# Second attention of a hybrid layer stack: row softmax of a tile, two operations per kind joined into one

**Trace summary.** One profiled execution on the slowest core, in us unless ns is written; L12 is line 12 of the kernel. 1 busy time (PEld: TensorE's weight loads), 2 busy tenths in 40 slices (PEclk: granted clock), 3 DMA queues, 4 the chain that ended last, 5 costly groups with the idle time before them and its releaser, 6 DMA issues. The chain is left out here.

```text
span 2167.7 us, 48347 instructions
## 1 busy us (share of the span) xinstructions
PE 1895.0 (87%) x19420; PEld 1672.3 (77%) x19420; DVE 1167.9 (54%) x3012; ACT 800.5 (37%) x1402; POOL 860.6 (40%) x670
## 2 busy tenths in 40 slices
PE   6988878629999999958998998988982999999998
PEld 4766656429999999955865865865761899999998
DVE  4777777524455444525466566466472544455443
ACT  2332323114555444522322332332230544555443
POOL 2223434355555665521101311321303465555564
PEclk9999999759999999977997997997995899999999
DMA  9500101133445444351000000000101444444542
GB/s 366 214 12 22 36 32 41 40 135 93 126 112 131 131 130 105 84 120 45 3 1 20 27 16 20 27 16 20 42 10 51 146 126 104 120 114 129 131 119 25
DMA packets 108586, 175.72 MB, mean 81 GB/s; under 512 B 13824, under 2 KB 89088, under 8 KB 106368
## 3 DMA queue, kind: packets, MB, share of 16 engines
q1 hardware_dynamic: 79232, 135.32, 18.6%
q0 software_dynamic: 29184, 38.03, 9.3%
HBM read 104.31 MB, written 69.01 MB: 80 GB/s over the span
## 5 line engine op out<-in xcount | busy, mean ns | idle before, releaser
L1010 ACT ACTIVATE g_e_h<-psum,expert_b 128x640 f32<-128x640 f32 x128 | 101.9, 796 | 226.1 <-PE psum L965 226.1
L1010 ACT ACTIVATE f_e_h<-psum,expert_b 128x640 f32<-128x640 f32 x128 | 101.9, 796 | 225.6 <-PE psum L965 225.6
L980 PE MATMUL psum<-g_e_w_high,g_e_hT_low 128*128 128x256 f32 x640 | 179.2, 280 | 0.0
L978 PE MATMUL psum<-g_e_w_high,g_e_hT_high 128*128 128x256 f32 x640 | 179.1, 280 | 0.0
L979 PE MATMUL psum<-g_e_w_low,g_e_hT_high 128*128 128x256 f32 x640 | 179.1, 280 | 0.0
L980 PE MATMUL psum<-f_e_w_high,f_e_hT_low 128*128 128x256 f32 x640 | 179.1, 280 | 0.0
L978 PE MATMUL psum<-f_e_w_high,f_e_hT_high 128*128 128x256 f32 x640 | 179.1, 280 | 0.0
L979 PE MATMUL psum<-f_e_w_low,f_e_hT_high 128*128 128x256 f32 x640 | 179.1, 280 | 0.0
L963 PE MATMUL psum<-g_e_tokT_high,g_e_w_high 128*128 128x320 f32 x512 | 163.4, 319 | 1.5 <-issue 1.5
L963 PE MATMUL psum<-f_e_tokT_high,f_e_w_high 128*128 128x320 f32 x512 | 163.1, 319 | 1.5 <-DVE f_e_tokT_low L1041 1.5
L964 PE MATMUL psum<-g_e_tokT_low,g_e_w_high 128*128 128x320 f32 x512 | 159.4, 311 | 0.0
(11 more groups left out here) (286 smaller groups left out, 5162.2 us busy)
## 6 DMA issues: line engine op xcount, KB each, us to landing
expert_w<-in_w SPq DMA_DIRECT2D x64, 1024.0 KB, 7.9
slots_dram<-a_zero SPq DMA_DIRECT2D x2, 10400.0 KB, 47.3
f_e_tok<-slots_dram SPq DMA_DIRECT2D x16, 650.0 KB, 9.3
g_e_tok<-slots_dram SPq DMA_DIRECT2D x16, 650.0 KB, 9.1
x_tokens_a<-in_x SPq DMA_DIRECT2D x4, 1024.0 KB, 10.2
x_middle<-x_tokens_a SPq DMA_DIRECT2D x8, 512.0 KB, 3.2
out<-x_tokens_b SPq DMA_DIRECT2D x8, 512.0 KB, 2.9
x_tokens_b<-x_middle SPq DMA_DIRECT2D x3, 1024.0 KB, 11.1
```

The lines of the kernel that those rows point to most:

```text
L978: pe.matmul(out, high, w2_high[:, v, c, :], start=(c == 0), stop=False)
L980: ins = pe.matmul(out, low, w2_high[:, v, c, :], start=False, stop=(c == KF - 1))
L1010: act.activation(h[:, c % RING, :].rearrange("p (a b) -> p a b", a=2), psum[:, 2 * (c % 2):2 * (c % 2) + 2, 0:HALF], ACT.Gelu, bias=b1b[:, ...
```

**Timings so far.**

| | before |
|---|---|
| median of 3 runs | 2168.61 us (2167.8 to 2169.21) |
| profiled execution | 2169.47 us, span 2167.7 us |
| PE (TensorE matmul) busy | 1895.0 us, 87% |
| DVE (VectorE) busy | 1167.9 us, 54% |
| ACT (ScalarE) busy | 800.5 us, 37% |
| POOL (GpSimd) busy | 860.6 us, 40% |

**Reference program.**

```python
b, n, d = hidden_states.shape                      # 4, 1024, 256
h, m = (HEADS, NUM_LANDMARKS)                      # 16, 64
q_l = q.reshape(b, h, m, l, dh).mean(axis=3)
k_l = k.reshape(b, h, m, l, dh).mean(axis=3)
sim1 = jnp.einsum('bhid,bhjd->bhij', q, k_l)
...
attn1 = jax.nn.softmax(sim1, axis=-1)
attn2_inv = _moore_penrose_pinv(attn2, PINV_ITERS)
out = attn1 @ (attn2_inv @ (attn3 @ v))
```

**Patch.** The maximum, the subtraction and the exponential of a tile each become one operation over both banks (1024 elements per partition in place of twice 512). The maximum waits until both banks are written. The scores of the next tile wait for the whole subtraction; before, each bank waited for its own. ScalarE's copy `oT`, which stood between the two exponentials, now stands behind the one. The semaphores count tiles instead of halves.

```diff
@@ scalar engine, rows @@
-                    def exponentials(half):
-                        if step < BT:
-                            act.wait_ge(S["s1_shifted"], 2 * (BT * b + step) + half + 1)
-                            at_least(act, S["e1T_psum"], 2 * (BT * b + max(step - 1, 0)))
-                            act.activation(e1[:, step % 2, 8 * half:8 * half + 8, :], s1[:, half, :, :], ACT.Exp, scale=SIM1).then_inc(S["e1_ready"], 1)
-                    exponentials(0)
+                    if step < BT:
+                        act.wait_ge(S["s1_shifted"], BT * b + step + 1)
+                        at_least(act, S["e1T_psum"], 2 * (BT * b + max(step - 1, 0)))
+                        act.activation(e1[:, step % 2, :, :].rearrange("p (a h) j -> p a h j", a=2), s1[:, :, :, :], ACT.Exp, scale=SIM1).then_inc(S["e1_ready"], 1)
                     if 0 <= step - 2 < BT:
                         i = BT * b + step - 2
                         act.wait_ge(S["oT_psum"], i + 1)
                         at_least(act, S["y_psum"], i)
                         act.activation(oT[:, :, :], bank[5][:, 0:256].rearrange("p (k t) -> p k t", k=KD), ACT.Copy).then_inc(S["oT_ready"], 1)
-                    exponentials(1)
                     if 0 <= step - 1 < BT:
@@ tensor engine, pairs @@
-                            at_least(pe, S["s1_shifted"], 2 * BT * b)
+                            at_least(pe, S["s1_shifted"], BT * b)
@@ tensor engine, rows @@
                         for half in range(2):
-                            at_least(pe, S["s1_shifted"], 2 * BT * b + max(2 * step + half - 1, 0))
+                            at_least(pe, S["s1_shifted"], BT * b + step)
                             pe.matmul(bank[half][:, :], qT[:, half, P * step:P * step + P], k_blk[:, half, :, :],
                                       start=True, stop=True).then_inc(S["s1_psum"], 1)
...
-                        pe.wait_ge(S["e1_ready"], 2 * i + 2)
+                        pe.wait_ge(S["e1_ready"], i + 1)
@@ vector engine, rows @@
-                        for half in range(2):
-                            n = 2 * (BT * b + step) + half
-                            s_ps = bank[half][:, :].rearrange("p (h j) -> p h j", h=8)
-                            dve.wait_ge(S["s1_psum"], n + 1)
-                            dve.tensor_reduce(max1[:, half, :], s_ps, AX_X, ALU.max).then_inc(S["s1_chain"], 1)
-                            dve.wait_ge(S["s1_chain"], n + 1)
-                            at_least(dve, S["e1_ready"], 2 * BT * b + max(2 * step + half - 1, 0))
-                            dve.tensor_tensor(s1[:, half, :, :], s_ps, max1[:, half, :].unsqueeze(2).to_broadcast([P, 8, 64]),
-                                              ALU.subtract).then_inc(S["s1_shifted"], 1)
+                        i = BT * b + step
+                        s_ps = psum[:, 0:2, :].rearrange("p a (h j) -> p a h j", h=8)
+                        dve.wait_ge(S["s1_psum"], 2 * i + 2)
+                        dve.tensor_reduce(max1[:, :, :], s_ps, AX_X, ALU.max).then_inc(S["s1_chain"], 1)
+                        dve.wait_ge(S["s1_chain"], i + 1)
+                        at_least(dve, S["e1_ready"], i)
+                        dve.tensor_tensor(s1[:, :, :, :], s_ps, max1[:, :, :].unsqueeze(3).to_broadcast([P, 2, 8, 64]),
+                                          ALU.subtract).then_inc(S["s1_shifted"], 1)
```

**Forecast.** The prediction took each call of `rows` to be bound by a chain through three engines, none full. Longer calls (53 us), first two calls (12 us) and clock (8 us) sum to +73 us, 2242 us, between 2215 and 2275.

**Effect.** New time over old: 1.0643, so slower.

| | before | after |
|---|---|---|
| median of 6 runs | 2168.20 us (2162.46 to 2169.21) | 2305.93 us (2296.34 to 2313.57) |
| span of the profiled execution | 2167.7 us | 2304.5 us |
| DVE / ACT busy | 1167.9 / 800.5 us | 1160.5 / 796.1 us |
| PE busy | 1895.0 us | 1975.6 us |

The change makes the kernel slower: after / before is 1.0643, 95% interval 1.0624 to 1.0662, or 137.7 us more. VectorE and ScalarE do a little less work, as they have fewer operations. TensorE has the same 19420 matmuls and is busy for 80.6 us longer.

What follows compares the result with a forecast made beforehand.

Steps and rivals of the forecast that it cites:

- A call is a chain through three engines, and no engine is full: In `rows`, TensorE, VectorE and ScalarE wait on one another in turn; the change was forecast to remove overlap from this.
- The other side of the forecast: VectorE's queue, not the chain, sets the calls; saved fixed cost counts on 32 tiles, for 2159 us; 4% chance of faster.
- What the joined operations take: Operations over 1024 elements: about 1.22 us for maximum and subtraction, 1.16 us estimated for the exponential with the same slope.
- The projection starts near 6.0 us of a call instead of 3.54: Subtraction ends at about 4.6 us, exponential at 5.7, then `oT` takes about 0.4 us before the output projection.
- A call grows by 2.2 us, 53 us in all: Later projection, less about 0.3 us that comes back, costs 2.2 us in each of 24 calls, six per batch.
- what comes back behind the projection: About 0.3 us of a call's delay returns, since the product with `z_blk` loses a separate wait of its own.
- The first two calls of a batch lose 3 us, 12 us in all: Their scores and subtractions no longer alternate by banks, costing about 3 us per batch, 12 us in all.
- 8 us for the clock: Longer idle stretches of TensorE may lower its clock, slowing scores from 1.96 to 3.62 us; 8 us allowed.

**Why the prediction was too low, and where it was right.**

The main cause of the measured loss of 138 us is TensorE's clock. `rows` is called once for each tile of 128 tokens, 8 tiles to a batch, and in each call TensorE's output projection waits for ScalarE's copy `oT`. After the change this copy stands behind one long exponential, which itself waits for the joined maximum and subtraction, so that at the full clock the projection starts 5.90 us into a call instead of 3.54. TensorE stands idle for 1.84 to 2.85 us ahead of it in calls 2 to 7 of a batch, and behind that stretch most of the matmuls of a call run while the granted clock is at its lower level (1.2 GHz of 2.4). One call took 14.05 us at a mean granted clock of 0.62, and the same work took 9.24 us at 1.00. With the idle stretch filled by matmuls that nobody reads, and the chain of waits unchanged, a call took 9.26 us in the mean of 20 and the kernel 2215.7 us instead of 2305.9 us. So 90 of the 138 us go with the clock. The 47 us that stay are the longer chain, 56 us by the durations at the full clock, less some 7 us that the kernel before itself lost to the clock and the filled one hardly does.

Point by point:

- *A call is a chain through three engines, and no engine is full.* Right. After the change VectorE is busy for 5.3 us and ScalarE for 2.2 us of a call of 9.24 us at the full clock, and the three joined operations follow each other without overlap. The other side of the forecast (VectorE's queue sets the calls, and the saved fixed cost makes the kernel faster) did not come about: VectorE's work did fall, by 7.4 us in all, and the kernel became slower by 138.
- *What the joined operations take.* 1.22 us was expected for maximum and subtraction, and they took 1225 ns. The exponential was put at 1.16 us with VectorE's slope; it took 1.056 us.
- *The projection starts near 6.0 us of a call instead of 3.54.* Right: 5.90 us at the full clock.
- *A call grows by 2.2 us, 53 us in all.* Somewhat too much: 9.24 - 7.40 = 1.84 us, or 44 us for 24 calls. Two small terms were off: the exponential by 0.1 us, and what comes back behind the projection. From its start to the next scores it was 7.40 - 3.54 = 3.86 us before and 9.24 - 5.90 = 3.34 us after, so 0.52 us came back instead of 0.3.
- *The first two calls of a batch lose 3 us, 12 us in all.* Right for the full clock: with the idle time filled, the scores of call 1 came 4.53 us behind those of call 0 and those of call 2 another 8.14 us later in three of the four batches, against 2.60 and 7.12 us in the batches before that kept the full clock: 2.95 us.
- *8 us for the clock.* This is the step that failed. The forecast named the mechanism, but set it at a tenth of its size: the clock costs 77 us in the 24 calls and about 5 us more in the first two calls of the four batches together, 82 us beyond what it cost the kernel before. The trace before held what was needed to see that 8 us was too little. Ahead of the product with `z_blk` of call 1 TensorE was idle for 1.92 to 2.02 us in all four batches, and the scores that followed took 3.36 to 3.76 us instead of 1.96. A stretch of nearly 3 us in every call could be worked out: before, the projection started 3.54 us into a call behind 0.49 us of idle time, so the work ahead of it ends at about 3.1 us, and the forecast put the projection at 6.0. The stretch comes round in each call, so it was likely that the clock would be lost in most of them and not now and then.

The Trainium skill (TensorE: Matmul & The Clock Gate, the section HAM oscillation, by the name of the activity monitor that gates the clock) describes this pattern: a wait in each round of a loop throttles TensorE again, so that every round starts slow. The rows after the change agree in kind, with scores of 3.4 to 3.8 us in 20 of the 24 calls; the waits in the skill's example are of 3 to 5 us, and here 2.85 us and less were enough.

Neither join is the sole cause. With only maximum and subtraction joined the kernel took 2279.5 us (idle stretch 2.4 us, call 8.81 us at the full clock, 11.4 in the mean); with only the exponential joined it took 2234.5 us (2.25 us, 8.64 and 10.0). Both joined, but the copy `oT` put ahead of the exponential, took 2234.1 us (2.07 us, 8.43 and 9.7). The two single losses, 111 and 66 us, make 177 and not 138. Neither of their parts adds up: at the full clock a call grew by 1.41 and 1.24 us against 1.84 with both joins, and the clock cost 2.6 and 1.4 us of a call against 3.4. Why they overlap in this measure no run shows. The cost of the clock alone rose with the idle stretch: 1.3 us of a call at 2.07 us of idle time, 1.4 at 2.25, 2.6 at 2.4 and 3.4 at 2.85. Before, it was 0.2 us in the mean, and two thirds of that fell in call 2 of the batches, behind the idle stretch of about 2 us in call 1. These kernels differ also in where the stretch lies in a call, so that this is an order and not a law. Filling the stretch was tried for the changed kernel only.

**What to carry to other kernels.**

Two halves of a tile that go through three engines are a pipeline of their own: joining them saves a fixed cost per operation (here 0.15 to 0.2 us each) but takes away the overlap, and whatever stands behind the joined operation in its engine's queue waits with it. When a change lets TensorE wait longer in every round of a loop, write down the length of the new idle stretch, look in the trace of the kernel before for a stretch as long, and price the matmuls behind it by what they took there. To learn how much of a loss is the clock's, fill the stretch with matmuls that nobody reads and look at the time again.

**What the hardware showed that was not expected.**

- Idle stretches of only 2.0 to 2.9 us, with TensorE busy ahead of them and behind, were enough for the lower clock in most calls; in the kernel with `oT` ahead, 2.07 us of idle time was still followed by scores of 3.66 us.
- The length of the last idle stretch does not decide alone. In three calls of the kernel before, the scores took 2.90 to 3.49 us although no idle stretch of the call before was longer than 0.5 us, for instance these, on PE:

```profile
1126.41 3.49 PE L1575 MATMUL psum<-n_k_blk,n_qT 128*128 128x512 f32 x4
```

- Added work made the kernel faster: 200 matmuls by the profile's count, among them 136 of 512 columns (63.6 us busy) and 48 of 256 (14.3 us), took the changed kernel from 2305.9 to 2215.7 us:

```profile
L1563 PE MATMUL psum<-const 128*128 128x512 f32 x136 | 63.6, 593 | 0.0
...
L1563 PE MATMUL psum<-const 128*128 128x256 f32 x48 | 14.3, 379 | 0.0
```
- Within one trace of the changed kernel one round of the same work took between 9.24 us (from projection to projection, granted clock 1.00) and 14.1 us (from scores to scores, 0.62).
